# The product with V of the second attention half: both heads of a pair in one visit, alternating

## The chip, the cores and the metric

The kernel runs on the eight cores of one Trainium2 chip. Each core has a matrix engine (TensorE, PE in the profile, with its weight loads as PEld), VectorE (DVE), ScalarE (ACT), GpSimd (POOL) and a queue of transfers (SyncE, SP). The cores don't talk to each other: four batches are split in two token sets each, and every core does one set from input to output. The metric is device microseconds of the slowest core. The profile shows one execution, on the slowest core of it, which is core 6 here.

## What is computed

The reference is one layer: attention with compressed keys, then a feed-forward part of four products.

```python
kc = conv_general_dilated(x^T, Wconv, window_strides=(3,))    # keys from every third position
k_tmp = concatenate([x[:, :1, :], kc])
q, k, v = x @ Wq.T, k_tmp @ Wk.T, k_tmp @ Wv.T                 # 16 heads of 64
scores = einsum('bhqd,bhkd->bhqk', q, k) * HD ** (-0.5) + mask * -1e9
p = softmax(scores)
o = einsum('bhqk,bhkd->bhqd', p, v)                            # the product with V
x = x + layernorm(o @ Wo.T + bo)
...
h = silu(x w1) * (x w2);  h = gelu(h h1);  h = gelu(h h2);  y = h w3
x = x + layernorm(y)
```

The input of the attention and of the feed-forward part is normalised first. A core owns 2,048 tokens.

## The kernel before

A core's tokens go in two halves of 1,024. The first part of the program makes keys, values and queries and does the attention of the first half (tiles `ps_a`, `ps_c`, `po_a`). The second half's attention is woven into the feed-forward part of the first half: the first loop of `tensor_program` runs over 88 units `u` of weights, two halves each, and after the feed-forward matmuls of a half unit `hs = 2 * u + half` it calls `beside(hs)`. The order on each engine is written out by hand; engines wait for one another by semaphores alone.

`beside(hs)` works on step `i = hs - B0` with `B0 = 2`. There are 128 steps: 8 pairs of heads `hp`, 8 tiles `jj` of 128 queries, and the two heads `hh` of a pair, which alternate from step to step. So an even step is the first head of a pair and the next odd step is the second head, of the same queries. A step's `scores_b(i)` writes one score tile `ps_b`; there is only one such tile, so `scores_b` waits until ScalarE has exponentiated the step before (`s_exp`). VectorE takes the maximum (L786), ScalarE the exponential (L1060), VectorE normalises, SP transposes the result by DMA into one of three tiles `pt_b[i % 3]` (L535). With `LAG = 2`, `times_v_b(i)` multiplies it with V two steps later (L1365). It takes one matmul per 128 keys, `_nkt(8 + jj)` of them: 6, 7, 8, 8, 9, 10, 10 and 11 for the eight tiles of queries, so 1,104 in all. V's 64 columns of a head are the weights, the transposed probabilities move through. The first head's result goes to partitions 0 to 63 of `po_b`, the second head's to partitions 64 to 127.

The first half's `times_v_a` (L1182) does a product of the same shape for both heads of a pair in one loop, alternating.

In the first 16 units the feed-forward matmuls (L1416) write pairs of tiles that ScalarE (silu, L1077) and VectorE (the gate, `hsl`, L850) must have read before the next but one is written (`s_hev`). From unit 16 on they are L1437, with 32 matmuls for each half unit. `s_pv` counts finished products with V: the transposes wait for it (`s_pv >= i - 2`), and so do the loads of the next pair of heads (at multiples of 16) and ScalarE's copy of `po_b` (L1069, at multiples of 8).

Of the kernel before, what the change touches and what calls it, by code (L numbers as in the profile page):

```python
# [65 lines left out]
def _nkt(j):  # L66
    return 11 if j == 15 else 2 * (j // 3) + (1 if j % 3 == 0 else 2)
# [104 lines left out]
LAG = 2  # L172
# [26 lines left out]
def build_core_program():  # L199
# [21 lines left out]
    with stack:  # L221
# [15 lines left out]
        s_tr, s_pg, s_sa, s_pva, s_s, s_pv, s_wom, s_tx, s_mm = (  # L237
            sem(n) for n in ("tr", "pg", "sa_mm", "pva", "s_mm", "pv", "wom", "x2_tr", "ffn_mm"))
# [54 lines left out]
        vb = [at(f"vb{i}", TOP + 5632 + 2816 * i, TKP, BF16) for i in range(2)]  # L293
        qb = [at(f"qb{i}", TOP + 11264 + 2048 * i, 1024, BF16) for i in range(2)]
        p_b = [at(f"pb{i}", TOP + 15360 + 2816 * i, TKP, BF16) for i in range(2)]
        pt_b = [at(f"ptb{i}", TOP + 20992 + 2816 * i, TKP, BF16) for i in range(3)]
# [32 lines left out]
        with contextlib.ExitStack() as st:  # L329
# [3 lines left out]
            po_b = st.enter_context(nc.psum_tensor("po_b", [128, 512], F32))  # L333
# [5 lines left out]
        cut = lambda buf, i, w: buf[:, i * w:(i + 1) * w]  # L339
# [5 lines left out]
        before, stored, slot, g, e, k, last = [], [], [], 0, 0, 0, 0  # L345
# [65 lines left out]
        step = lambda i: (i // 16, (i % 16) // 2, i % 2)  # L411
        ptb_sem = lambda i: (s_ptb[i % 3], 16 * (i // 3 + 1))
# [723 lines left out]
        def tensor_program(t):  # L1136
# [93 lines left out]
            for n, (it, b, k) in enumerate(zip(FIRST, before, slot)):  # L1230
# [14 lines left out]
                if it[0] == "t":  # L1245
                    i = it[1]
# [3 lines left out]
                    for kd in range(8):  # L1250
                        ins = t.transpose(cut(ptr[i % 2] if early else prt[k % 3], kd, 128), cut(lb[i % 3], kd, 128),
                                          ident[:, :])
                    ins.then_inc(s_tr, 1)
                elif it[0] == "cp":
                    for w in range(3):
                        wait_w(1 + w)
                        for i in range(4):
                            if w == 0:
                                t.wait_ge(s_pev, b + i - 5)
                            for kd in range(8):  # L1260
                                ot = 4 * it[2] + i
                                ins = t.matmul(pg[(b + i) % 6][:, 0:384], cut(wcv[w], kd, D)[:, ot * 128:(ot + 1) * 128],  # L1262
                                               cut(xT[0], kd, 1152)[:, w * 384:(w + 1) * 384],
                                               start=(w == 0 and kd == 0), stop=(w == 2 and kd == 7))
                            if w == 2:
                                ins.then_inc(s_pg, 1)
                elif it[0] == "c":
                    _, c, ot, w = it
                    t.wait_ge(s_tev1, T0[c] + 9 if c < 3 else 32)
                    for kd in range(8):  # L1270
                        ins = t.matmul(pgk[:, 0:NK[c]], cut(wcv[w], kd, D)[:, ot * 128:(ot + 1) * 128],  # L1271
                                       cut(xT[c % 2], kd, 1152)[:, w * NK[c]:(w + 1) * NK[c]],
                                       start=(w == 0 and kd == 0), stop=(w == 2 and kd == 7))
                    if w == 2:
                        ins.then_inc(s_pg, 1)
                elif it[0] == "q":
                    _, c, sub, ot = it
                    _, qn, g0 = QS[c][sub]
# [3 lines left out]
                    for kd in range(8):  # L1282
# [5 lines left out]
                        else:  # L1288
                            rhs = xk[:, 0:639].rearrange("p (w c) -> p w c", w=3)[:, :, 64:128]
                        ins = t.matmul(pgk[:, 0:qn], cut(wq, kd, D)[:, ot * 128:(ot + 1) * 128], rhs,  # L1290
                                       start=(kd == 0), stop=(kd == 7))
                    ins.then_inc(s_pg, 1)
                elif it[0] == "k":
                    _, c, ot = it
# [10 lines left out]
                    for kd in range(8):  # L1305
                        ins = t.matmul(pgk[:, 0:kn], cut(wk, kd, D)[:, ot * 128:(ot + 1) * 128],  # L1306
                                       ktmp[c % 2][:, kd, 0:kn], start=(kd == 0), stop=(kd == 7))
                    ins.then_inc(s_pg, 1)
                elif it[0] == "v":
                    _, kt, half = it  # L1310
# [3 lines left out]
                    for kd in range(8):  # L1314
                        ins = t.matmul(pgk[:, :], ktmp[c % 2][:, kd, (kt - 3 * c) * 128:(kt - 3 * c + 1) * 128],  # L1315
                                       cut(wv, kd, D)[:, half * 512:(half + 1) * 512],
                                       start=(kd == 0), stop=(kd == 7))
# [12 lines left out]
            def scores_b(i):  # L1330
                hp, jj, hh = step(i)
                k, w = hp % 2, _nkt(8 + jj) * 128
                if i % 16 == 0:
                    t.wait_ge(s_kvq[k], 48 * (hp // 2 + 1))
                if i == 0:
                    t.wait_ge(s_z, 8)
                    t.wait_ge(s_txe, 8)
                    t.wait_ge(s_oeva, 16)
                else:
                    t.wait_ge(s_exp, i)  # L1340
                kind = _kind(8 + jj)
                m0, on_pe = w - MASK_W[kind], i < MASK_PE
                for c0 in range(0, w, 512):
                    c1 = min(w, c0 + 512)
                    ins = t.matmul(ps_b[:, c0:c1], qb[k][hh * 64:hh * 64 + 64, jj * 128:(jj + 1) * 128],  # L1345
                                   kb[k][hh * 64:hh * 64 + 64, c0:c1], start=True, stop=not on_pe or c1 <= m0)
                if on_pe:
                    for c0 in range(0, w, 512):
                        a, b = max(c0, m0), min(w, c0 + 512)
                        if a < b:  # L1350
                            ins = t.matmul(ps_b[:, a:b], ident[:, :],
                                           maskb[:, MASK_AT[kind] + a - m0:MASK_AT[kind] + b - m0],
                                           start=False, stop=True)
                ins.then_inc(s_s, 1)

            def times_v_b(i):
                hp, jj, hh = step(i)
                n, k = i // 8, hp % 2
                s, val = ptb_sem(i)
                t.wait_ge(s, val)  # L1360
                if i % 8 == 0 and n:
                    t.wait_ge(s_oev, n)
                nkt = _nkt(8 + jj)
                for kt in range(nkt):
                    ins = t.matmul(po_b[hh * 64:hh * 64 + 64, (jj % 4) * 128:(jj % 4 + 1) * 128],  # L1365
                                   vb[k][:, kt * 128 + hh * 64:kt * 128 + hh * 64 + 64],
                                   cut(pt_b[i % 3], kt, 128), start=(kt == 0), stop=(kt == nkt - 1))
                ins.then_inc(s_pv, 1)


            def beside(hs):

                i = hs - B0
                if LAG <= i < 128 + LAG:
                    times_v_b(i - LAG)
                if 0 <= i < 128:
                    scores_b(i)
                if (r := wo_tile(hs)) >= 0:
                    project(1, r, wo_ps(1, r))

            for ch in range(2):
                for u in range(88):
# [3 lines left out]
                    for half in range(2):  # L1386
                        hs = 2 * u + half
                        if u < 16:
                            for s in (2 * hs, 2 * hs + 1):
# [24 lines left out]
                                for w12 in range(2):  # L1414
                                    for kd in range(8):
                                        ins = t.matmul(pf[2 * (s % 2) + w12][:, :], cut(wt, w12 * 8 + kd, 128),  # L1416
                                                       x2T[ch][:, kd * 1024 + th * 512:kd * 1024 + th * 512 + 512],
                                                       start=(kd == 0), stop=(kd == 7))
                                ins.then_inc(s_mm, 1)
                        elif u < 80:  # L1420
                            wt = ring[U % 3]
                            i = 2 * (u - 16) + half
# [9 lines left out]
                            for k in range(32):  # L1432
                                if k == 31 and i == 64:
                                    t.wait_ge(s_gel, 128 * ch + 63)
                                if k == 31 and i == 65:
                                    t.wait_ge(s_gel, 128 * ch + 64)
                                ins = t.matmul(pf[2 * (m % 2) + th][:, :], cut(wt, k, 128),  # L1437
                                               src[:, k * 1024 + th * 512:k * 1024 + th * 512 + 512],
                                               start=(k == 0), stop=(k == 31))
                            ins.then_inc(s_mm, 1)  # L1440
                        if ch == 0 and u < 80:
                            beside(hs)
                    if u >= 80:
# [3 lines left out]
                        for i, tt in enumerate(W3_ORDER[f]):  # L1447
# [10 lines left out]
                            for kk in range(8):  # L1458
                                k = 8 * kq + kk
                                ins = t.matmul(pf[(tt + 4) % 8][:, :],  # L1460
                                               hsl[:, k * 1024 + tt * 128:k * 1024 + tt * 128 + 128], cut(wt, kk, 512),
                                               start=(kq == 0 and kk == 0), stop=(kq == 3 and kk == 7))
# [67 lines left out]
```

## Time and profile before

| | us |
|---|---|
| median of the 3 runs shown | 3301.39 |
| lowest, highest of them | 3154.12, 3582.43 |
| the profiled execution | 3170.86 |
| span of its slowest core (6) | 3169.3 |
| spans of its other cores | 3138.2 to 3160.9 |
| PE busy in the span | 3055.2 |

The profiled execution takes 1.6 us more than the span of its slowest core, from the first to the last instruction. It lies near the lowest of the three runs, and 131 us below their median. A profile lists for each engine its busy time; the chain that ended last is the work that sets the end, followed back from the last instruction; a timeline lists instructions in order of time, and a group of matmuls in it ends with the modelled end of the last one, which overlaps the start of the next.

### The profile page before, as it was taken

The numbers are of one execution on the slowest core, as the hardware profiler recorded it, in microseconds if no ns is written. First come the engines' busy times: TensorE is split into PE (matmuls) and PEld (weight loads), VectorE is DVE, ScalarE is ACT, GpSimd is POOL, SyncE is SP. The second block draws the span as 40 slices with busy tenths as digits, with TensorE's granted clock in tenths as the row PEclk, the third lists the DMA queues.
The fourth block names the chain that finished last, engine by engine and source line by source line (L and its number), as shares of the span: only waits on it lengthen the run. The fifth ranks groups of instructions, "written<-read, shape, count | busy, mean of one in ns | idle before, by whom it ended". The sixth has DMA issues, their size and how long they took to land.

```text
span 3169.3 us, 42272 instructions; the slowest of 8 cores (3138.2 to 3169.3 us)
## 1 busy us (share of the span) xinstructions
PE 3055.2 (96%) x15766; PEld 1427.7 (45%) x15766; DVE 1138.5 (36%) x1715; ACT 1086.9 (34%) x1623; POOL 172.0 (5%) x236
## 2 busy tenths in 40 slices
PE   4999888999999999999999999999999999999997
PEld 3445533444444444444444444444444444444443
DVE  6254555555444443444433325332111111111123
ACT  4145544666555555555523401211001010101002
POOL 1122410000000000000000000300000000000002
PEclk9879988999999999999999999999999999999999
DMA  8753973665666667666574553744344334433452
GB/s 282 240 135 81 219 201 120 187 178 166 173 172 177 174 168 179 165 175 171 158 251 174 189 196 133 266 146 168 141 156 160 150 144 159 160 147 145 160 205 94
DMA packets 295833, 543.91 MB, mean 172 GB/s; under 512 B 222640, under 2 KB 223792, under 8 KB 246480
## 3 DMA queue, kind: packets, MB, share of 16 engines
q1 hardware_dynamic: 283008, 506.46, 51.6%
q0 software_dynamic: 12624, 34.75, 3.4%
q8 instruction: 129, 2.11, 0.3%
q14 instruction: 72, 0.59, 0.1%
HBM read 456.59 MB, written 32.11 MB: 154 GB/s over the span
## 4 chain that ended last, share of the span: by engine, by line
PE 91%; DMA 3%; DVE 3%; issue 1%; ACT 1%; SPq 0%; DVEq 0%; POOLq 0%; ACTq 0%
PE pf L1437 56%; PE pf L1416 14%; PE pf L1460 7%; PE po_b L1365 2%; PE ps_b L1345 2%; PE pr L1271 2%; DMA stage<-aw 2%; PE pf L1217 1%; DMA ptc<-pc 1%; PE pr L1315 1%; PE pr L1306 1%; PE pg L1262 1%; PE pr L1217 0%; PE po_a L1182 0%; DVE att L760 0%
## 5 line engine op out<-in xcount | busy, mean ns | idle before, releaser
L1437 PE MATMUL pf<-hsl,ring 128*128 128x512 bf16 x4096 | 895.3, 379 | 0.0
L1437 PE MATMUL pf<-csl,ring 128*128 128x512 bf16 x4096 | 892.0, 379 | 0.0
L695 DVE CAST ring<-stage 128x2048 bf16<-128x2048 f32 x352 | 424.3, 1225 | 952.3 <-PE pf L1437 819.4
L1437 PEld LDWEIGHTS pf<-hsl,ring 128*128 128x128 bf16 x4096 | 395.6, 98 | 490.3 <-issue 22.1
L1437 PEld LDWEIGHTS pf<-csl,ring 128*128 128x128 bf16 x4096 | 397.1, 98 | 487.0 <-issue 14.1
L1416 PE MATMUL pf<-x2T,ring 128*128 128x512 bf16 x2048 | 450.6, 381 | 5.8 <-DVE hsl L850 5.8
L1416 PEld LDWEIGHTS pf<-x2T,ring 128*128 128x128 bf16 x2048 | 199.9, 98 | 242.1 <-issue 10.4
L1087 ACT ACTIVATE hsl<-pf,scales 128x512 bf16<-128x512 f32 x128 | 87.9, 687 | 463.7 <-PE pf L1437 463.1
L1087 ACT ACT_TABLE_LOAD x116 | 148.8, 1283 | 280.5 <-PE pf L1437 280.4
L1060 ACT ACT_TABLE_LOAD x128 | 164.2, 1283 | 174.6 <-DVE att L786 174.6
L1087 ACT ACTIVATE csl<-pf,scales 128x512 bf16<-128x512 f32 x128 | 87.9, 687 | 391.3 <-PE pf L1437 390.5
L1460 PE MATMUL pf<-ring,hsl 128*128 128x512 bf16 x1024 | 221.3, 379 | 0.0
L786 DVE TENSOR_REDUCE att<-ps_b 128x1 f32<-128x1024 f32 (+5 forms) x128 | 167.2, 1306 | 10.1
L850 DVE SCALAR_TENSOR_TENSOR hsl<-pf,scales,silu 128x512 bf16<-128x512 f32 x128 | 96.0, 750 | 186.4 <-ACT silu L1077 186.2
L1077 ACT ACTIVATE silu<-pf,scales 128x512 f32<-128x512 f32 x128 | 87.9, 687 | 194.6 <-PE pf L1416 184.5
L1460 PEld LDWEIGHTS pf<-ring,hsl 128*128 128x128 bf16 x1024 | 100.2, 98 | 120.8
L1060 ACT ACTIVATE pb<-ps_b,att 128x1024 bf16<-128x1024 f32 (+5 forms) x128 | 151.1, 1180 | 1.5
L784 DVE TENSOR_TENSOR ps_b<-ps_b,maskb 128x128 f32<-128x128 f32 (+1 forms) x98 | 32.6, 332 | 277.8 <-PE ps_b L1345 277.8
L792 DVE RECIPROCAL att<-att 128x1 f32<-128x1 f32 x128 | 21.0, 164 | 213.2 <-ACT pb L1060 213.2
L1271 PE MATMUL pr<-xT,wcv 128*128 128x384 bf16 (+1 forms) x576 | 97.5, 329 | 0.0
L1365 PEld LDWEIGHTS po_b<-ptb,vb 128*64 128x64 bf16 x1104 | 65.0, 109 | 54.2 <-issue 54.2
L1365 PE MATMUL po_b<-ptb,vb 128*64 128x128 bf16 x1104 | 85.6, 222 | 0.0
(147 smaller groups left out, 1760.4 us busy)
## 6 DMA issues: line engine op xcount, KB each, us to landing
stage<-fw SPq DMA_DIRECT2D x352, 1024.0 KB, 5.4
stage<-aw SPq DMA_DIRECT2D x32, 1024.0 KB, 7.4
lx<-x_kv SPq DMA_DIRECT2D x33, 512.0 KB, 7.6
xresa<-x_own SPq DMA_DIRECT2D x8, 512.0 KB, 8.1
xp_d<-xresa POOLq DMA_DIRECT2D x8, 512.0 KB, 4.4
xresb<-x_own SPq DMA_DIRECT2D x8, 512.0 KB, 6.1
xp_d<-xresb POOLq DMA_DIRECT2D x8, 512.0 KB, 4.3
xra<-xp_d SPq DMA_DIRECT2D x8, 512.0 KB, 8.3
```

The source lines that it names most:

```text
L695: v.tensor_copy(dst, stage[STAGE_OF[p]][:, :]).then_inc(s_cast, 1)
L786: v.tensor_reduce(att[:, i % 4:i % 4 + 1], ps_b[:, 0:w], AX.X, ALU.max, negate=True).then_inc(s_max, 1)
L850: v.scalar_tensor_tensor(hsl[:, m * 1024 + th * 512:m * 1024 + th * 512 + 512], pf[2 * (s % 2) + 1][:, :], scales[:, 32 + m:33 + m], silu[ ...
L1060: a.activation(p_b[i % 2][:, 0:w], ps_b[:, 0:w], AF.Exp, bias=att[:, k:k + 1], scale=1.0, accum_out=att[:, 4 + k:5 + k]).then_inc(s_exp, 1)
L1077: a.activation(silu[s % 2][:, :], pf[2 * (s % 2)][:, :], AF.Silu, bias=0.0, scale=scales[:, m:m + 1]).then_inc(s_silu, 1)
L1087: a.activation(dst[:, m * 1024 + th * 512:m * 1024 + th * 512 + 512], pf[2 * (m % 2) + th][:, :], AF.Gelu, bias=0.0, scale=scales[:, 64 + ...
L1271: ins = t.matmul(pgk[:, 0:NK[c]], cut(wcv[w], kd, D)[:, ot * 128:(ot + 1) * 128], cut(xT[c % 2], kd, 1152)[:, w * NK[c]:(w + 1) * NK[c]], ...
L1345: ins = t.matmul(ps_b[:, c0:c1], qb[k][hh * 64:hh * 64 + 64, jj * 128:(jj + 1) * 128], kb[k][hh * 64:hh * 64 + 64, c0:c1], start=True, sto ...
L1365: ins = t.matmul(po_b[hh * 64:hh * 64 + 64, (jj % 4) * 128:(jj % 4 + 1) * 128], vb[k][:, kt * 128 + hh * 64:kt * 128 + hh * 64 + 64], cut( ...
L1416: ins = t.matmul(pf[2 * (s % 2) + w12][:, :], cut(wt, w12 * 8 + kd, 128), x2T[ch][:, kd * 1024 + th * 512:kd * 1024 + th * 512 + 512], sta ...
L1437: ins = t.matmul(pf[2 * (m % 2) + th][:, :], cut(wt, k, 128), src[:, k * 1024 + th * 512:k * 1024 + th * 512 + 512], start=(k == 0), stop= ...
L1460: ins = t.matmul(pf[(tt + 4) % 8][:, :], hsl[:, k * 1024 + tt * 128:k * 1024 + tt * 128 + 128], cut(wt, kk, 512), start=(kq == 0 and kk == ...
```

## The change

`times_v_b` is no longer called in each step for the step two before. It is called only in odd steps, for both heads of a pair: it waits for both transposed tiles, and its loop over keys issues a matmul for the first head and one for the second in turn. Both heads' last matmuls count up `s_pv`. The rest of the program is the same, and the number of matmuls too.

```diff
             def times_v_b(i):
-                hp, jj, hh = step(i)
+
+                hp, jj, _ = step(i)
                 n, k = i // 8, hp % 2
-                s, val = ptb_sem(i)
-                t.wait_ge(s, val)
+                for hh in range(2):
+                    s, val = ptb_sem(i + hh)
+                    t.wait_ge(s, val)
                 if i % 8 == 0 and n:
                     t.wait_ge(s_oev, n)
                 nkt = _nkt(8 + jj)
                 for kt in range(nkt):
-                    ins = t.matmul(po_b[hh * 64:hh * 64 + 64, (jj % 4) * 128:(jj % 4 + 1) * 128],
-                                   vb[k][:, kt * 128 + hh * 64:kt * 128 + hh * 64 + 64],
-                                   cut(pt_b[i % 3], kt, 128), start=(kt == 0), stop=(kt == nkt - 1))
-                ins.then_inc(s_pv, 1)
+                    for hh in range(2):
+                        ins = t.matmul(po_b[hh * 64:hh * 64 + 64, (jj % 4) * 128:(jj % 4 + 1) * 128],
+                                       vb[k][:, kt * 128 + hh * 64:kt * 128 + hh * 64 + 64],
+                                       cut(pt_b[(i + hh) % 3], kt, 128), start=(kt == 0), stop=(kt == nkt - 1))
+                        if kt == nkt - 1:
+                            ins.then_inc(s_pv, 1)
 
 
             def beside(hs):
 
                 i = hs - B0
-                if LAG <= i < 128 + LAG:
-                    times_v_b(i - LAG)
+                if LAG <= i < 128 + LAG and (i - LAG) % 2:
+                    times_v_b(i - LAG - 1)
```

On TensorE, in the first two steps that have a product with V, the order before was this (`pf` are the feed-forward tiles, `ps_b` the scores, `ptb_126` and `ptb_127` the transposed probabilities of the first and second head, `x32` a row of 32 equal instructions):

```order
L1416 MATMUL pf<-x2T_162,ring_165 128x512 x32
L1365 MATMUL po_b<-ptb_126,vb_120 64x128 x6
L1345 MATMUL ps_b<-kb_118,qb_122 128x512
L1345 MATMUL ps_b<-kb_118,qb_122 128x384
L1351 MATMUL ps_b<-maskb,ident 128x128
L1416 MATMUL pf<-x2T_162,ring_166 128x512 x32
L1365 MATMUL po_b<-ptb_127,vb_120 64x128 x6
```

The same place in the changed kernel, up to the first matmuls of the visit that now does both heads:

```order
L1420 MATMUL pf<-x2T_162,ring_165 128x512 x32
L1345 MATMUL ps_b<-kb_118,qb_122 128x512
L1345 MATMUL ps_b<-kb_118,qb_122 128x384
L1351 MATMUL ps_b<-maskb,ident 128x128
L1420 MATMUL pf<-x2T_162,ring_166 128x512 x32
L1368 MATMUL po_b<-ptb_126,vb_120 64x128
L1368 MATMUL po_b<-ptb_127,vb_120 64x128
L1368 MATMUL po_b<-ptb_126,vb_120 64x128
L1368 MATMUL po_b<-ptb_127,vb_120 64x128
```

The first head's six matmuls have left the earlier step, where the scores now follow the feed-forward matmuls directly, and stand between the second head's six in the next step.

The following pair's visit, on TensorE with the waits shown, is this in the changed kernel:

```order
L1345 MATMUL ps_b<-kb_118,qb_122 128x512 [waits sexp]
L1345 MATMUL ps_b<-kb_118,qb_122 128x512
L1351 MATMUL ps_b<-maskb,ident 128x256
L1420 MATMUL pf<-x2T_162,ring_164 128x512 [waits cast,hev]
L1420 MATMUL pf<-x2T_162,ring_164 128x512 x15
L1420 MATMUL pf<-x2T_162,ring_164 128x512 [waits cast,hev]
L1420 MATMUL pf<-x2T_162,ring_164 128x512 x15
L1368 MATMUL po_b<-ptb_128,vb_120 64x128 [waits ptb_in2,ptb_in0]
L1368 MATMUL po_b<-ptb_126,vb_120 64x128
```

The two waits for transposed tiles, which stood at two steps before, now stand ahead of one matmul, and none is left in the step ahead of it. VectorE, ScalarE, GpSimd and SP have the same instructions in the same order as before.

## Rows read from the trace of the kernel before

**Rows 1.** The page: span, chain that ended last, groups of the second half's V product

```profile
span 3169.3 us, 42272 instructions; the slowest of 8 cores (3138.2 to 3169.3 us)
...
PE 91%; DMA 3%; DVE 3%; issue 1%; ACT 1%; SPq 0%; DVEq 0%; POOLq 0%; ACTq 0%
PE pf L1437 56%; PE pf L1416 14%; PE pf L1460 7%; PE po_b L1365 2%; PE ps_b L1345 2%; PE pr L1271 2%; DMA stage<-aw 2%; PE pf L1217 1%; DMA ptc<-pc 1%; PE pr L1315 1%; PE pr L1306 1%; PE pg L1262 1%; PE pr L1217 0%; PE po_a L1182 0%; DVE att L760 0%
...
L1365 PEld LDWEIGHTS po_b<-ptb,vb 128*64 128x64 bf16 x1104 | 65.0, 109 | 54.2 <-issue 54.2
L1365 PE MATMUL po_b<-ptb,vb 128*64 128x128 bf16 x1104 | 85.6, 222 | 0.0
```

**Rows 2.** Busy time by stretch: length, PE, PEld, DVE, ACT, POOL, PEclk, DMA, GB/s

```profile
0.00:553.00 553.00, 459.65 (x3070) 252.17 (x3070) 277.46 (x593) 243.33 (x601) 109.70 (x188) 0.88 0.66 182
553.00:1594.00 1041.00, 1041.00 (x5509) 473.84 (x5509) 467.74 (x661) 597.45 (x674) 8.07 (x7) 1.00 0.65 173
1594.00:3169.00 1575.00, 1554.60 (x7192) 701.65 (x7189) 393.28 (x463) 246.16 (x349) 54.27 (x41) 1.00 0.46 167
```

**Rows 3.** Chain that ended last, around the first V product: start, length, work

```profile
545.62 0.43 PE ps_b L1345 x2
...
546.21 6.91 PE pf L1416 x32
553.12 0.45 PE po_b L1365 x6
553.57 0.48 PE ps_b L1345 x2
```

**Rows 4.** The same chain later: one V product of each other size

```profile
701.13 0.51 PE po_b L1365 x7
...
717.46 0.56 PE po_b L1365 x8
...
750.24 0.62 PE po_b L1365 x9
...
1577.58 0.68 PE po_b L1365 x10
...
1585.96 0.73 PE po_b L1365 x11
```

**Rows 5.** Timeline of PE: twelve alternating matmuls of the first half and their successor

```profile
347.86 0.53 PE L1182 MATMUL po_a<-ptc,va 128*64 128x128 bf16 x12
348.32 0.99 PE L1290 MATMUL pr<-xT,wq 128*128 128x384 bf16 x5
```

**Rows 6.** Timeline of PE: six matmuls of one head of the second half

```profile
685.05 0.52 PE L1365 MATMUL po_b<-ptb,vb 128*64 128x128 bf16 x6
685.51 0.55 PE L1345 MATMUL ps_b<-kb,qb 64*128 64x512 bf16 x2
```

**Rows 7.** Busy time by stretch, around rows 5 (columns as in rows 2)

```profile
347.00:349.00 2.00, 2.00 (x25) 1.02 (x24) 1.22 (x3) 0.53 (x2) 1.67 (x4) 1.00 0.84 145
```

**Rows 8.** Timeline of one of the widest softmax steps

```profile
921.03 0.19 ACT L1060 ACTIVATION_READ_ACCUMULATOR pb<-ps_b,att 128x1 f32 x1
...
923.69 0.77 PE L1345 MATMUL ps_b<-kb,qb 64*128 64x512 bf16 x3
```

**Rows 9.** Timeline of the gate and its waiter: half unit 18, the tightest after unit 2

```profile
668.61 0.75 DVE L850 SCALAR_TENSOR_TENSOR hsl<-pf,scales,silu 128x512 bf16<-128x512 f32 x1 [1.15 <-ACT silu L1077]
...
669.83 1.03 PE L1416 MATMUL pf<-x2T,ring 128*128 128x512 bf16 x4
```

**Rows 10.** The same in half unit 3, which has no V product

```profile
545.15 0.75 DVE L850 SCALAR_TENSOR_TENSOR hsl<-pf,scales,silu 128x512 bf16<-128x512 f32 x1 [1.31 <-ACT silu L1077]
...
545.98 0.23 PE L1351 MATMUL ps_b<-maskb,ident 128*128 128x128 bf16 x1
...
546.05 0.81 PE L1416 MATMUL pf<-x2T,ring 128*128 128x512 bf16 x3
```

**Rows 11.** Span and mean granted clock of two cores

```profile
core 3: 3138.2 us, clock 0.988
core 6: 3169.3 us, clock 0.977
```

## The prediction

> **What bounds the kernel now.** I read the page first. The chain that ended last is 91% TensorE, and 2% of the span on it is the second half's product with V, `po_b` [rows 1]. Then I cut the span at that product's first and last instruction. Between 553 and 1594 us TensorE is busy for 1041.00 of 1041.00 us at a granted clock of 1.00, while VectorE and ScalarE are busy for 468 and 597 us and the DMA engines for 0.65 of the time [rows 2]. So in this stretch nothing but TensorE's own order sets the time, and a microsecond less of it is a microsecond less of the stretch, as long as no wait appears. Behind it TensorE is busy for 1554.6 of 1575 us [rows 2], so what is won there reaches the end.
>
> Last I went along the chain within the stretch. Each step is a piece of feed-forward matmuls, a piece of `po_b`, and pieces of scores and mask. The step without a product with V has the same 6.91 us feed-forward piece as those with one, and the scores take over directly [rows 3]. So the `po_b` piece, which holds the switch into this product as well as its matmuls, is what a step pays for it: 0.45 us for 6 matmuls [rows 3], 0.51, 0.56, 0.62, 0.68 and 0.73 us for 7, 8, 9, 10 and 11 [rows 4]. That is 0.056 us for each matmul ((0.73 - 0.45) / 5) and 0.114 us for each visit (0.45 - 6 x 0.056). One tile of queries has 6, 7, 8, 8, 9, 10, 10, 11 matmuls in turn, which sums to 0.45 + 0.51 + 2 x 0.56 + 0.62 + 2 x 0.68 + 0.73 = 4.79 us for one head. With 16 heads it is 76.6 us, the 2% of the chain.
>
> **What the change removes.** The even steps lose their visit. There are 64 of them, one piece of each size for each of 8 pairs: 8 x 4.79 = 38.3 us, if the visits in the odd steps stay as long as they are.
>
> **What it adds to the odd steps.** A visit there now has twice the matmuls, in turn to the lower and the upper half of `po_b`'s partitions. The nearest rows are the first half's product, which has this shape and this alternation already: 12 matmuls, six for each head, at 347.86 us, and the next product starts 0.46 us later [rows 5]. Six matmuls of one head alone take 0.46 us to the start of what follows them [rows 6]. So two heads in turn cost what one costs; the two halves run side by side. The granted clock was 1.00 at the first place too [rows 7], so this is no difference of clock. The bounds are 0 and what the rounding of both starts leaves, 0.01 us for each of 64 visits, 0.6 us; I take 0, as both rows give the same 0.46 us.
>
> The second counting up of `s_pv` ends a matmul that is issued anyway. Its price on this path I bound by the same rounding, 0 to 0.6 us, and take 0: who waits for `s_pv` (a transpose, ScalarE's copy) is not waited for by TensorE within the step. The Trainium skill speaks against it: "TensorE: Matmul & The Clock Gate", Part 3 (the cost: per-tile semaphore tail), puts 26.3 ns on each further increment, an estimate of 64 x 0.0263 = 1.7 us, by which the sum would be 3135.0. No row here shows two such increments at the end of a visit.
>
> **What it moves.** The two waits for transposed tiles now stand ahead of one matmul, with the second head's feed-forward behind them. The second head's product is where it was, two steps behind its scores, and the first head's is a step later than it was, so neither tile is wanted earlier. The third tile is free for the next transpose, which waits for the product three steps before: of an even step that was done in the step ahead, of an odd step it is done at the start of the same step, ahead of its scores. ScalarE's copy and the loads of heads wait for odd steps, whose products keep their place. No queue but TensorE's changes.
>
> **What hides it, and where the cover ends.** A step without a product is shorter by up to 0.73 us, and two other engines have that much less time. The scores wait for the exponential of the step before: in one of the widest steps that ends at 921.03 + 0.19 = 921.22 us, and the next scores start at 923.69 us, 2.47 us later [rows 8]. Less 0.73, some 1.7 us remain; the wait stays hidden. The gate is tighter. In the first 32 half units the feed-forward matmuls wait for VectorE's `hsl`. In half unit 18 the gate ends at 668.61 + 0.75 = 669.36 us and the waiter starts at 669.83 us, 0.47 us later [rows 9], and an 11-matmul piece of 0.73 us goes from between. That leaves it 0.26 us short, plus the way of the semaphore. That way takes at most 0.15 us: in half unit 3 the gate ends at 545.90 us and the waiter starts at 546.05 us, 0.07 us behind the start of the mask's matmul, the spacing it would have anyway [rows 10]. So TensorE waits there for some 0.4 us. Counting all half units from 4 to 30 in the same way, two more (11 and 17) come out at nothing, so up to 0.15 us each, and the rest keep 0.18 us or more. I take 0.7 us for the three, with 0 to 2 as bounds.
>
> **Sum.** 38.3 - 0.7 = 37.6 us off the profiled execution's own 3170.86 us (a span of 3169.3 us and 1.6 us around it): 3133.3 us, a ratio of 0.988. The profiled execution is near the lowest of the runs shown, 3154.12, and 131 us below their median, 3301.39; the same saving off the median would be 3263.8.
>
> **Rivals.** (a) **The halves don't overlap here.** Then the matmuls keep 0.056 us each and only the 64 visits' fixed part goes: 64 x 0.114 = 7.3 us, 3163.6 us. For it: the second half's weight loads take 109 ns each, twice the spacing of its matmuls [rows 1], and could be what is shared. Against it: rows 5 and 6, where the first half's loads have the same shape. The Trainium skill states a rule by which it would come out so: the same page, Part 3 (the mechanism: what overlaps and what doesn't), says that a weight load overlaps with matmuls in flight only where their row groups differ, and both heads here use all rows. By that rule the time would be this rival's 3163.6 us; the trace disagrees with it, at 0.46 us for twelve [rows 5].
>
> (b) **Each change of half costs what a visit costs**, 0.114 us, as if the array had to be emptied each time. A visit of 2n matmuls has 2n - 1 changes, 1104 - 64 = 1040 in all, 118.6 us; less the 7.3 us for the visits that is 111.3 us more: 3282 us, 3.5% slower. It makes the kernel slower from 7.3 / 1040 = 7 ns for each change on. For it: in this stretch every change of shape costs 0.114 us, and `po_b`'s neighbours are of another shape than the first half's. Against it: rows 5 again; there the changes are the same ones.
>
> (c) **VectorE's gate takes over in the first 32 half units.** With more delay than I counted, each removed piece there comes back as a wait: 14 pieces lie there, eight of the first pair of heads (4.79 us) and six of the second (0.45 + 0.51 + 2 x 0.56 + 0.62 + 0.68 = 3.38 us), 8.2 us, for 3141 us. For it: margins of 0.2 us in a third of these steps. Against it: the margins of the others, which exceed the semaphore's 0.15 us.
>
> **How the numbers follow.** The forecast gets 0.85, (a) 0.05, (b) 0.04, (c) 0.06. The likeliest case's own range is 3102 to 3171: the low end is the best core's span [rows 11] as the whole chip's, 3138.2 + 1.6 - 37.6, since the slowest core changes from run to run and core 6 lost its time ahead of 553 us, at a clock of 0.88 [rows 2]; the high end is no gain at all. This holds (a) and (c) as well. As the shown median stands far above the profiled execution, and another median may do the same, the range goes up to 3264, the sum made against the median. A measurement of this kernel can tell 2% or so from no change, 63 us. Faster than that is out of reach of the mechanism, since all of `po_b` on the chain is 76.6 us: 0.04, for runs that differ in other things. Slower by as much is (b) and such runs: 0.05. Within 2%: 0.91.
>
> **What would show it.** In the changed profile the chain has 64 pieces of `po_b` of 12 to 22 matmuls, each as long as the pieces of 6 to 11 were, with a sum near 38 us; even steps go from feed-forward to scores; the stretch from first to last `po_b` shrinks from 1041 to some 1003 us, a step less at its start, with the clock at 1.00. TensorE's waits for `hsl` there come to under 2 us. Pieces of 0.78 us and more for 12 matmuls show (a), of some 2 us (b), waits for `hsl` of some 8 us (c). I am wrong altogether if TensorE waits for the exponential or for the transposed tiles, or if the granted clock falls in the stretch.

## The result, and the profile after

The changed kernel took 3118.32 us (median of five runs, 3115.55 to 3680.71). Its ratio to the kernel before is 0.9867, with a 95% interval of 0.983 to 0.9904; a second comparison (e5 below) gave 0.9876 (0.9855 to 0.9896). Both hold the forecast ratio of 0.988. In some executions of either kernel the cores of a die show a lower granted clock and the time is longer (3680.71 us here, with 0.81 on cores 0 to 3); both ratios leave such runs out, and with them the 3301.39 us that was shown as the median of the kernel before. The runs that they keep took 3150 to 3172 us for the kernel before, and 3116 to 3129 us for the changed one.

The page of the changed kernel, its span and chain (they answer to [rows 1]), with the product with V now at L1368:

```profile
span 3114.5 us, 42272 instructions; the slowest of 8 cores (3101.7 to 3114.5 us)
...
PE 90%; DMA 3%; DVE 3%; issue 2%; ACT 2%; SPq 0%; DVEq 0%; POOLq 0%; ACTq 0%
PE pf L1441 57%; PE pf L1420 13%; PE pf L1464 7%; PE ps_b L1345 2%; PE pr L1271 2%; PE pf L1217 1%; DMA stage<-aw 1%; PE po_b L1368 1%; DMA ptc<-pc 1%; PE pr L1315 1%; PE pr L1306 1%; PE pg L1262 1%; PE pr L1290 1%; DVE att L760 0%; PE pr L1217 0%
```

The product's share of the chain has halved, from 2% to 1%. The groups of L1368 say the same of its busy time (count, then busy us and mean ns of one):

```profile
L1368 PE MATMUL po_b<-ptb,vb 128*64 128x128 bf16 x1104 | 43.0, 222 | 0.2 <-DMA ptb<-pb 0.2
L1368 PEld LDWEIGHTS po_b<-ptb,vb 128*64 128x64 bf16 x1104 | 32.7, 109 | 27.3 <-issue 27.3
```

There are as many matmuls as before, each as long as before, but they cover 43.0 us instead of 85.6 [rows 1]: they lie side by side. On the chain (start, length, work) the pieces look like this around the first visit of a later pair of heads:

```profile
907.90 7.01 PE pf L1441 x32
914.91 0.48 PE ps_b L1345 x2
915.39 7.01 PE pf L1441 x32
922.40 0.46 PE po_b L1368 x12
922.86 0.48 PE ps_b L1345 x2
```

At 914.91 us, in the even step, the scores follow the feed-forward matmuls directly. In the odd step twelve matmuls take 0.46 us, as six did before (0.45 us, [rows 3]). The single records show them in pairs: the twelve start at 0, 3, 80, 83, 136, 139, 191, 195, 247, 251, 303 and 307 ns from the first (medians over the eight visits of this size), and the scores at 458 ns. The second head's matmul starts 3 to 4 ns behind the first head's, and the next pair 56 ns later. The largest size is the same story:

```profile
1536.87 0.73 PE po_b L1368 x22
```

22 take 0.73 us, as 11 did [rows 4]. The chain has 64 such pieces, 38.6 us in all.

The stretch that the change touches I measure from the start of the first score matmul of the second half to the start of the last matmul of its product with V. A tile's view gives both, as the first and last start of each kind of instruction (the times stand behind the durations in ns, the shapes behind the times):

```profile
L1345 PE MATMUL ps_b<-kb,qb x320: 216/376/387, 518.5 to 1522.6; 64*128 64x512 bf16 x128, 64*128 64x256 bf16 x16, 64*128 64x128 bf16 x8, 64*128 64x384 bf16 x8
...
L1368 PE MATMUL po_b<-ptb,vb x1104: 216/219/243, 541.3 to 1537.4; 128*64 128x128 bf16 x184
```

So the stretch is 1537.4 - 518.5 = 1018.9 us on this core, and 1018.6 to 1019.1 us over the eight. Before it was 1056.2 us on seven cores and 1057.5 us on one. The difference, 37.6 us on the cores without a further wait, is the whole effect of the change. From the first to the last product with V alone it is 996.1 us, and 1041.2 us before: 37.6 us less for the saving, and 7.5 us less as the first visit now comes a step later. The prediction's 1003 us for this length holds the saving alone, though it names the step. The stretches of the changed kernel (length, then busy us of PE, PEld, DVE, ACT and POOL, granted clock, DMA share, GB/s) say that TensorE is still the bound there, at a granted clock of 1.00, the 2.4 GHz level, as in [rows 2]:

```profile
0.00:518.00 518.00, 421.76 (x2998) 238.53 (x2999) 269.55 (x581) 233.40 (x589) 110.72 (x188) 0.93 0.71 193
518.00:1538.00 1020.00, 1019.50 (x5588) 448.70 (x5587) 475.58 (x672) 608.41 (x687) 8.05 (x7) 1.00 0.69 178
1538.00:3114.00 1576.00, 1555.44 (x7183) 701.52 (x7181) 390.89 (x463) 245.94 (x348) 51.89 (x41) 0.99 0.46 167
```

The profiled executions differ by more, 3170.86 - 3116.00 = 54.9 us. The rest lies ahead of the stretch: on the slowest core it began at 538.1 us before and begins at 518.5 us here, 19.6 us earlier, of which 2 us are lost again behind it. Behind it the cores of both kernels take 1574 to 1577 us. In the kernel before, cores 6 and 7 had a granted clock of 0.80 between 100 and 180 us, the other six 0.96 to 0.98:

```profile
100.00:180.00 80.00, 71.97 (x362) 37.75 (x361) 24.45 (x36) 18.62 (x45) 14.25 (x23) 0.80 0.64 201
```

That is core 6 before. The change has no instruction in that time.

### The profile page after: what moved, and what is told of

The parts are those of the page before. It is cut to its first block, busy times and chain, and to the rows that moved or that the text cites. A ratio compares the mean times of both kernels' runs of the same rounds, so it can differ in the third digit from the quotient of the medians.

```text
span 3114.5 us, 42272 instructions; the slowest of 8 cores (3101.7 to 3114.5 us)
## 1 busy us (share of the span) xinstructions
PE 2996.7 (96%) x15766; PEld 1388.8 (45%) x15766; DVE 1136.0 (36%) x1715; ACT 1087.7 (35%) x1623; POOL 170.7 (5%) x236
## 4 chain that ended last, share of the span: by engine, by line
PE 90%; DMA 3%; DVE 3%; issue 2%; ACT 2%; SPq 0%; DVEq 0%; POOLq 0%; ACTq 0%
PE pf L1441 57%; PE pf L1420 13%; PE pf L1464 7%; PE ps_b L1345 2%; PE pr L1271 2%; PE pf L1217 1%; DMA stage<-aw 1%; PE po_b L1368 1%; DMA ptc<-pc 1%; PE pr L1315 1%; PE pr L1306 1%; PE pg L1262 1%; PE pr L1290 1%; DVE att L760 0%; PE pr L1217 0%
## 5 line engine op out<-in xcount | busy, mean ns | idle before, releaser
L1271 PE MATMUL pr<-xT,wcv 128*128 128x384 bf16 (+1 forms) x576 | 86.9, 305 | 0.0
```

## The experiments

**e0, the kernel before once more.** No edit.

> The kernel before, unchanged, in a second profiled execution. My theory: the change works only between the first score matmul of the second half and its last product with V; that stretch took 1056.2 us on all eight cores before and 1018.6 to 1019.1 us after, and the remaining 15 to 20 us by which the profiled executions differ lie in the head of the program, ahead of that stretch, where one pair of cores had a lower granted clock in the profiled execution before. So here the stretch is 1056.2 us again within 0.2 us, the time from its end to the end of the program is 1574 to 1576 us, and if no core's head is long (first scores at 508 to 521 us instead of 538) the time is 3140 to 3157 us, not 3171. Rival: the change also shortens the head or the tail, by some 17 us; then the head here is again some 530 us or more on the slowest core and the time 3165 or more.

Measured: 3181.22 us, with the stretch at 1056.2 us on seven cores and 1056.6 us on core 0. The condition I had set, no long head, did not come about: cores 2 and 3 began the stretch at 528.3 and 535.7 us. The clock rows of cores 2 and 3 in this execution show the same loss as core 6 before, now on another pair (one row for each core, between 100 and 180 us), while core 1 of the same die shows none:

```profile
core 1: us, PE busy (x) PEld busy (x) DVE busy (x) ACT busy (x) POOL busy (x), PEclk, DMA share, GB/s
100.00:180.00 80.00, 70.35 (x431) 39.64 (x429) 31.71 (x55) 24.35 (x61) 14.61 (x23) 0.98 0.67 213
...
core 2: us, PE busy (x) PEld busy (x) DVE busy (x) ACT busy (x) POOL busy (x), PEclk, DMA share, GB/s
100.00:180.00 80.00, 77.97 (x392) 41.12 (x391) 23.99 (x35) 18.19 (x44) 14.07 (x23) 0.81 0.62 201
...
core 3: us, PE busy (x) PEld busy (x) DVE busy (x) ACT busy (x) POOL busy (x), PEclk, DMA share, GB/s
100.00:180.00 80.00, 75.62 (x365) 39.44 (x364) 21.81 (x26) 13.98 (x32) 14.78 (x23) 0.79 0.63 204
```

And cores 0 and 1 lost time at the very end, which I had not expected: behind the stretch they took 1605 and 1601 us, the other six 1574 to 1577, with a mean granted clock of 0.86 over the last 280 us of core 0 and 0.97 over the last 248 us of core 6:

```profile
2900.00:3180.00 280.00, 261.77 (x1056) 112.45 (x1076) 57.24 (x77) 30.32 (x51) 18.68 (x8) 0.86 0.37 137
```

```profile
2890.00:3138.00 248.00, 227.79 (x1040) 103.58 (x1059) 56.91 (x76) 30.31 (x51) 18.67 (x8) 0.97 0.40 150
```

What follows: but for single waits the stretch repeats to a tenth of a microsecond, and most of what differs between these executions goes with a pair of cores that loses its clock for a while, ahead of the stretch or behind it. The time is over the 3165 us that the rival named, but not from its cause: the slowest core's first scores come at 517.6 us here, and it lost its time at the end. The rival, that the change also wins in the head, falls: the cores without such a loss begin the stretch at 508 to 520 us in the kernel before, in both its profiled executions, and at 508 to 520 us in the changed one. Beside this run the kernel before took 3155.63 us in an execution with all cores at a mean granted clock of 0.985 to 0.989, within the 3140 to 3157 us of my theory.

**e1, the two heads in turn, not alternating.**

```diff
-                for kt in range(nkt):
-                    for hh in range(2):
+                for hh in range(2):
+                    for kt in range(nkt):
```

> The changed kernel, but within a visit all matmuls of the first head and then all of the second. My theory (the two halves run side by side): only the visits' fixed part is saved, 64 x 0.114 = 7.3 us, so the stretch is 1056.2 - 7.3 = some 1049 us and a visit of 12 takes 0.79 us on the chain. Rival (the gain is the visits, and alternation as such does nothing): the stretch is 1019 us as in the changed kernel, visits of 12 at 0.46 us.

Measured: a stretch of 1036.55 us on six cores (1036.9 and 1040.4 us on two that wait at their first visit), between the two, and 0.59 us for a visit of 12, as the chain shows:

```profile
546.93 0.59 PE po_b L1368 x12
```

The largest visit took 1.15 us there (0.73 us alternating). So visits alone are not the gain: 18 us of 37.6 go when the alternation goes. But my theory missed by 12.5 us as well. Over all sizes a visit is 0.195 us shorter than two heads one behind the other (64 x 0.195 = 12.5 us). The single records of one visit with eight matmuls for each head show why; these are the starts in ns from the first, in order of time, and a + marks the last matmul of a head, which counts up `s_pv`. The records don't name the head; the spacing of 56 ns and the marks tell the two apart:

```
0  80  135  191  247  253  303  334  359  390  415+  445  501  557  613  669+
```

The first head's eight are 0, 80, 135, 191, 247, 303, 359 and 415. The second head's first starts at 253 ns, 6 ns behind the first head's fifth and ahead of its sixth, seventh and eighth, which stand before it in the program. So a matmul to the other half passes three that haven't started yet.

**e2, the same alternation into one half.**

```diff
-                        ins = t.matmul(po_b[hh * 64:hh * 64 + 64, (jj % 4) * 128:(jj % 4 + 1) * 128],
+                        up = hh * (kt == nkt - 1)
+                        ins = t.matmul(po_b[up * 64:up * 64 + 64, (jj % 4) * 128:(jj % 4 + 1) * 128],
...
-                                       cut(pt_b[(i + hh) % 3], kt, 128), start=(kt == 0), stop=(kt == nkt - 1))
+                                       cut(pt_b[(i + hh) % 3], kt, 128), start=(kt + hh == 0 or up == 1),
+                                       stop=(kt == nkt - 1))
```

> The changed kernel with the same alternation of heads, but the second head's matmuls go to the same lower half of the partitions, except the last one of each visit. It leaves the computation changed: both heads' products are summed in the first head's rows. My theory (what runs side by side are the two halves of the columns): a visit of 12 takes some 0.75 to 0.79 us and the stretch is some 1047 to 1049 us. Rival (alternating between two tiles and two sets of weights is what counts, whichever half they go to): visits of 0.46 us and 1019 us.

Measured on cores 4 to 7, whose mean granted clock was 0.98 to 0.99 (0.85 on the others): 1045.3 us, visits of 12 in 0.73 us, of 14 in 0.84 us.

```profile
537.32 0.73 PE po_b L1369 x12
...
553.26 0.84 PE po_b L1369 x14
```

That is 7.3 us for the visits and 64 x 0.056 = 3.6 us for the one matmul of each visit that still goes to the other half: 1056.2 - 10.9 = 1045.3. I had left the 3.6 out. The rival, that it is the turns that count, falls: what runs side by side is the two halves.

**e3, every product twice.**

```diff
-                for kt in range(nkt):
-                    for hh in range(2):
+                for n2 in range(2):
+                    for kt in range(nkt):
+                        for hh in range(2):
...
-                        if kt == nkt - 1:
+                            if n2 and kt == nkt - 1:
```

> The changed kernel with every product with V done twice over in the same alternation; the second pass starts anew, so the result is the same. My theory: 552 further pairs of matmuls at 0.056 us for a pair, 30.9 us, so the stretch is 1018.8 + 30.9 = some 1050 us, and the even steps don't change. Rival (the second half is hidden only in part, or behind the switch into the product): more than 40 us, up to 1104 x 0.056 = 61.8 us, for a stretch of 1060 to 1080 us.

Measured: 1049.1 us on seven cores and 1051.2 us on one that waits for transposed tiles, so 30.5 us for 552 further pairs, 0.0553 us for a pair. The second head's matmul is hidden whole, not in part.

**e4, scores in the shape of the feed-forward matmuls.** A tile of queries for each head, the other head's 64 rows zeroed once by GpSimd:

```diff
+            def load_qb(hp, hh):
+                if hp:
+                    sy.wait_ge(s_s, 16 * hp - 1 + hh)
+                sy.dma_start(qb[hh][hh * 64:hh * 64 + 64, :],
+                             q_d[hp, hh * 64:hh * 64 + 64, 1024:2048]).then_inc(s_qb[hh], 16)
...
-                    ins = t.matmul(ps_b[:, c0:c1], qb[k][hh * 64:hh * 64 + 64, jj * 128:(jj + 1) * 128],
-                                   kb[k][hh * 64:hh * 64 + 64, c0:c1], start=True, stop=not on_pe or c1 <= m0)
+                    ins = t.matmul(ps_b[:, c0:c1], qb[hh][:, jj * 128:(jj + 1) * 128],
+                                   kb[k][:, c0:c1], start=True, stop=not on_pe or c1 <= m0)
...
```

> The changed kernel, and each head's queries in a tile of their own whose other 64 rows are zero, so that the scores use all 128 rows of keys, as the feed-forward matmuls do; the result is the same. In the profile after, every change of the array's shape costs 0.093 us over the matmul before it (feed-forward to scores 309 to 312 instead of 216 ns, scores of 256 to feed-forward 202 instead of 109). My theory: what is left of a visit's fixed part is that change of shape, and it goes where scores and feed-forward have one shape: two changes in each even step and one in each odd step, 64 x 3 x 0.093 = 17.9 us. The stretch from first score to last product falls from 1018.8 to some 1001 us, up to 1006 if more waits for the gate come up in the first 32 half units, and the time by 13 to 18 us to some 3100, a ratio of 0.981 to 0.983 to the kernel before. Rival: the price is that of a new group of tiles, whatever its shape, or scores over 128 rows cost more; then the stretch stays at 1018 to 1020 us or is longer.

Measured: 3102.14 us (3098.15 to 3106.4), a ratio of 0.9819 (0.9798 to 0.9841) to the kernel before, and a stretch of 1001.0 to 1001.6 us. Beside it on the same chip the changed kernel took 3118.87 us. On the chain the even step at 909.06 us shows it: 6.91 us of feed-forward instead of 7.01 us after the scores, and 0.38 us of scores instead of 0.48 (the same sizes as at 907.90 and 914.91 us above).

```profile
902.15 6.91 PE pf L1457 x32
909.06 0.38 PE ps_b L1361 x2
```

So a change of the array's shape between scores and feed-forward matmuls costs 0.092 us, 17.6 us for the 192 taken away, and the rival falls. The changes at a visit itself are still there, and no run takes them away. The starts in the changed kernel divide a visit's fixed part: the first `po_b` matmul starts 309 ns behind the last feed-forward matmul, where two feed-forward matmuls are 216 ns apart, and the second of a head starts 80 ns behind the first instead of 56. That is 93 + 24 = 117 ns, against the 0.114 us of the prediction, so some 0.02 us of it is not the price that e4 measured. This version beats both kernels. Its waits for VectorE's gate in the stretch came to 1.1 us, as the room there shrank again:

```profile
PE pf L1436 <- DVE hsl L863: 1.1, 3, 0.5
```

**e5, the changed kernel beside it.** No edit.

> The changed kernel, unchanged, beside the one before on one chip. My theory (the stretch is all that moved): stretch 1018.6 to 1019.1 us again, tail 1574 to 1577 us, and the time less than that of the kernel before by 37 us where both have all cores' heads and tails undisturbed, a ratio of 0.987 to 0.989. Rival (the change also wins in the head of the program): a ratio of 0.983 or less, with first scores ahead of 508 us.

Measured: 3118.87 us (3118.36 to 3120.91), a ratio of 0.9876 (0.9855 to 0.9896), stretch 1018.6 us on six cores and at most 1019.2, and 1574 to 1577 us behind it. The rival's ratio of 0.983 lies outside the interval. The nine runs of the kernel before that this ratio keeps have a median of 3156.57 us, 37.7 us more than the changed kernel's.

**e6, blocks of four, and e7, blocks of five.**

```diff
-                for kt in range(nkt):
-                    for hh in range(2):
+                for kt, hh in [(kt, hh) for k0 in range(0, nkt, 4) for hh in range(2)
+                               for kt in range(k0, min(k0 + 4, nkt))]:
...
```

Blocks of five have 5 in place of both 4s.

> The changed kernel with the heads taking turns in blocks of four matmuls instead of one. My theory after the heads in turn came out at 1036.6 us instead of 1049 us (the other half's matmul starts ahead of up to three earlier ones that haven't started yet: there the second head's first started 6 ns after the first head's fifth of eight, whose last came 168 ns later): the second head's first starts right behind the first head's first, with three passed over, and the stretch is 1018.6 to 1019.2 us as with strict turns. Rival (at a change of half some 0.2 us of what is in flight overlaps, and no matmul passes another that hasn't started): a block of four at 0.056 us each is 0.22 us, overlap is lost at each change, and the stretch is over 1022 us.

> The same with blocks of five. My theory (no more than three are passed over): the second head's first waits for the first head's second, 0.08 us later than in strict turns, and keeps that distance to the end of the visit: 64 x 0.082 = 5.2 us, a stretch of 1023.8 to 1024.4 us. Rival (what is passed over isn't limited to three, or is counted in time): 1018.6 us as with blocks of four, or as much more as blocks of four show.

Measured: 1020.0 us with blocks of four on five cores, 1023.7 us with blocks of five on seven (the others had a wait at the first visit). A visit of 12 on the chain, first for blocks of four (core 0), then for five:

```profile
531.71 0.47 PE po_b L1369 x12
```

```profile
539.07 0.54 PE po_b L1369 x12
```

Blocks of five cost what the theory said, 0.08 us for each visit (0.54 against 0.46), with the stretch 0.1 us below its range. Blocks of four came out 0.8 us above its range: the records show the second head 13 ns behind the first instead of 4, and 30 ns behind from the sixth matmul on in visits of eight and more for each head. That is a remainder which the limit of three doesn't explain; the rival's 1022 us and more it is not. All these matmuls are equally long, so no run tells whether the limit is three matmuls, so many instructions with their weight loads, or the 0.17 us that three take.

## Why the prediction was wrong where it was, and right elsewhere

**The step that failed is the base of the sum.** "37.6 us off the profiled execution's own 3170.86 us" took the time of an execution in which cores 6 and 7 had lost their clock ahead of the stretch; the text even said so of core 6 ("lost its time ahead of 553 us, at a clock of 0.88") and used it for the low end alone. Of the four runs of the changed kernel that the ratio keeps only one shows such a loss (3129.37 us, with cores 2 and 3 at a mean clock of 0.977 and 0.978), and the median of all five, 3118.32 us, is 15 us below the 3133.3 I gave. With the lowest run shown as the base, 3154.12 - 37.6 = 3116.5 us, against 3115.55 to 3118.32 us for the other three. The median of the kernel before in e5 gives 3156.57 - 37.6 = 3119.0 us, against 3118.87 us measured there. So the saving was right and the base some 14 us too high (3170.86 against 3156.57). A warning stood in [rows 11]: the spread of the cores' spans was 31 us, nearly as much as the effect, though all ran the stretch in 1056.2 us but one (1057.5).

**The high end went with it.** "The sum made against the median", 3264 us, gave no information: that median, 3301.39 us, lies 4% above the longest run that the ratios keep, and nothing in the change led there. Against it the forecast of 3133.3 us would itself be 5.1% faster and the measured time 5.5%, while the ratio of like runs is 0.9867. The prediction never said which of the two bases its "within 2%" (0.91) was meant for; it is right only for the second.

**The terms inside the stretch held.** 38.3 us for the 64 visits less 0.7 us for the gate was to leave 1056.2 - 37.6 = 1018.6 us; measured 1018.6. The visits stayed as long as they were: 0.46 and 0.73 us. The doubt whether two countings of `s_pv` cost something is settled: with one counting, in the first half, twelve matmuls took 0.46 us to what follows [rows 5], and with two they take 0.46 us. From first start to the scores six took 455 ns before and twelve take 458 ns, and those 3 ns are the second head's later start. The Trainium skill's 26.3 ns for each further increment ("TensorE: Matmul & The Clock Gate", Part 3, per-tile semaphore tail) does not show on TensorE here.

**The cover.** The gate was to be short in half units 11, 17 and 18, for 0.7 us in all. In 18 TensorE waited (timeline, idle time in brackets):

```profile
645.56 0.75 DVE L850 SCALAR_TENSOR_TENSOR hsl<-pf,scales,silu 128x512 bf16<-128x512 f32 x1 [1.15 <-ACT silu L1077]
...
645.89 0.23 PE L1351 MATMUL ps_b<-maskb,ident 128*128 128x128 bf16 x1
...
646.46 0.81 PE L1420 MATMUL pf<-x2T,ring 128*128 128x512 bf16 x3 [0.34 <-DVE hsl L850]
```

The gate ends at 646.31 us and its waiter starts 0.15 us later, where [rows 9] had 0.47 us between them. It starts 0.57 us behind the mask's matmul instead of 0.07 [rows 10], so it is 0.5 us late; I had said 0.4. In 11 and 17 the same distance is 0.23 and 0.11 us, so the three come to 0.71 us. In no other half unit from 5 on is the gate less than 0.178 us ahead of its waiter, which was to be 0.18. The softmax has 1.79 us left in its widest steps, where I had put 1.7.

One wait I had called fatal to the forecast is there, but small: on two cores TensorE waits at its first visit for a transposed tile. The waits of core 5 say so (us, times, longest):

```profile
PE po_b L1368 <- DMA ptb<-pb: 0.2, 1, 0.2
```

Core 0 of the kernel before has the same wait, 0.2 us, at the same place, and 0.4 us in e0. In e1, e3, e6 and e7 single cores wait there for up to 1.7 us; whether the change makes this wait likelier, so few executions don't show. "If TensorE waits for the transposed tiles" was too strict a test.

**Rivals.** (a), no overlap, falls by e3 and by the visits' length, and with it the rule of the Trainium skill ("TensorE: Matmul & The Clock Gate", Part 3, the mechanism) that a weight load overlaps with matmuls in flight only where row groups differ: here both heads use all rows, and 1,104 loads cover 32.7 us, half of what they did [rows 1]. (b), a change of half that costs as much as a visit, falls by the same rows; its 0.114 us is the fixed part of a visit, most of which has the size that e4 found for a change of the array's shape, and between the halves the next matmul starts 3 to 4 ns later. (c), the gate, took 0.7 us, not 8.

## What to carry to other kernels

Two products of 64 columns cost TensorE one when they go to the two halves of the output's partitions and, as measured here with 128 columns moving, at most three matmuls that haven't started stand between them in the program; a product that is alone in its half pays the full time, and each visit to another shape pays some 0.09 us on the way in and again on the way out. Where a profile shows a group on the chain whose twin in the same program runs alternating, the twin's rows price the change. And take the base of a forecast from the cores and runs that agree, with the stretch that the change touches measured apart: here it repeats to 0.1 us on most cores while whole executions differ by 30.

## What the hardware showed that I had not expected

**Matmuls to different halves pass one another.** In e1 the second head's first started ahead of three earlier matmuls of the first head, and in e2, where only the last matmul of a visit went to the upper half, that one started at 644 ns in visits of sixteen and the first head's last, which stands ahead of it in the program, at 806. A count at the end of the last matmul thus doesn't say that the one ahead of it in the other half is done, unless both advance in step or both count, as they do in this change. The Trainium skill ("TensorE: Matmul & The Clock Gate", Part 3, what overlaps and what doesn't) has matmuls start and end strictly in the program's order; for two halves of the columns these records say otherwise.

**A pair of cores loses clock alone.** Cores 6 and 7, 2 and 3, or 0 and 1 showed a granted clock of 0.79 to 0.81 over 80 us ahead of the second half's attention, or of 0.86 over the last 280 us, with the other two cores of the die at 0.96 to 0.98 in the same stretch, and took some 10 to 30 us longer there. The Trainium skill ("TensorE: Matmul & The Clock Gate", Part 1, peak-current limiter) has a limit of 13/16, or 0.81, that takes a whole die at a time; here it was two of its four cores, and between 517 and 1574 us of e0 all eight stood at 1.00. What sets it off no run here shows.
